# Rows of segments: one float32 product per tile in place of three bfloat16 products

**Trace summary.** How to read it: one execution, slowest core, us unless ns; L and a number is a source line. 1 busy time by engine, 2 the same in 40 slices (tenths; PEclk the granted TensorE clock), 3 DMA queues, 4 the chain that set the end, 5 groups by cost and what they waited for, 6 DMA issues and landing times.

```text
span 14443.5 us, 236206 instructions
## 1 busy us (share of the span) xinstructions
PE 7119.0 (49%) x82225; PEld 6798.2 (47%) x82226; DVE 6820.4 (47%) x7299; ACT 1165.9 (8%) x2448; POOL 8257.0 (57%) x8470
## 2 busy tenths in 40 slices
PE   2233332323352067897779978899622222222223
PEld 2232322222252067887778877788622222222223
DVE  6666555555532044788449864688311111111111
ACT  0000000000000022000222222100200000000000
POOL 5777777777745700463006610265277777777776
PEclk7666666666655556898559965799756555565565
DMA  3111111111110067433777768634311111111111
GB/s 84 63 63 63 63 63 63 63 63 63 62 32 1 1 209 236 141 115 113 234 231 231 231 185 235 183 115 110 77 20 19 20 20 20 20 20 20 20 20 24
DMA packets 991881, 1303.31 MB, mean 90 GB/s; under 512 B 208590, under 2 KB 793680, under 8 KB 989295
## 3 DMA queue, kind: packets, MB, share of 16 engines
q1 hardware_dynamic: 243496, 528.99, 12.2%
q0 software_dynamic: 317440, 452.07, 11.9%
q10 hardware_dynamic: 430848, 320.92, 7.4%
HBM read 875.88 MB, written 522.91 MB: 97 GB/s over the span
## 4 chain that ended last, share of the span: by engine, by line
POOL 45%; issue 22%; PE 21%; DVE 8%; DVEq 2%; SPq 0%; DMA 0%; ACT 0%; POOLq 0%; ACTq 0%
POOL sorted_attr L573 21%; POOL ov L625 21%; PE ps L1236 13%; PE ps L1268 5%; DVE ov L1060 5%; POOL zlo L591 3%; PE ps L1212 2%; DVE ov L1056 1%; DVE ov L1054 1%; PE ps L1332 1%; PE ps L1345 1%; DVEq L1027 1%; DVEq L1026 0%; SPq L418 0%; DVE accbuf L1043 0%
## 5 line engine op out<-in xcount | busy, mean ns | idle before, releaser
L625 POOL DMA_INDIRECT ov<-table,idx x3224 | 3087.2, 958 | 1218.2 <-issue 982.2
L573 POOL DMA_INDIRECT sorted_attr<-h,ov x3224 | 3114.5, 966 | 1027.1 <-issue 982.7
L608 POOL DMA_INDIRECT ov<-z,idxb x1488 | 1530.7, 1029 | 3347.7 <-issue 2729.4
L1281 PE MATMUL ps<-ov 128*48 128x112 f32 x6448 | 1160.1, 373 | 2922.4 <-DVE ov L1086 2922.4
L1281 PEld LDWEIGHTS ps<-ov 128*48 128x48 f32 x6448 | 1097.8, 191 | 2984.6 <-issue 2984.6
L1268 PE MATMUL ps<-ov 128*48 128x112 f32 x23808 | 2360.9, 260 | 222.7 <-DVE ov L1060 222.5
L1184 PE MATMUL ps<-ov,big 128*128 128x96 f32 x6448 | 1065.8, 346 | 2772.9 <-issue 1392.3
L1268 PEld LDWEIGHTS ps<-ov 128*48 128x48 f32 x23808 | 2278.2, 123 | 305.1 <-DVE ov L1060 189.6
L1236 PE MATMUL ps<-big,ov 125*128 x39168 | 1817.5, 211 | 1209.5 <-DVE ov L997 661.0
L1184 PEld LDWEIGHTS ps<-ov,big 128*128 128x128 f32 x6448 | 1047.6, 260 | 2781.4 <-issue 2781.4
L1236 PEld LDWEIGHTS ps<-big,ov 125*128 125x128 bf16 x39168 | 1693.3, 118 | 1333.7 <-issue 1308.2
(11 more groups left out here) (163 smaller groups left out, 4108.1 us busy)
## 6 DMA issues: line engine op xcount, KB each, us to landing
z<-ov ACTq DMA_DIRECT2D x816, 384.0 KB, 3.3
ov<-zlo SPq DMA_DIRECT2D x816, 256.0 KB, 4.1
sorted_attr<-nought SPq DMA_DIRECT2D x124, 768.0 KB, 7.1
ov<-sorted_attr SPq DMA_DIRECT2D x496, 192.0 KB, 3.0
h<-in_edge_attr_dram SPq DMA_DIRECT2D x123, 624.0 KB, 4.1
sorted_attr<-h,ov POOLq DMA_INDIRECT x3224, 2.1
ov<-table,idx POOLq DMA_INDIRECT x3224, 2.3
ov<-z,idxb POOLq DMA_INDIRECT x1488, 3.2
```

The costliest lines, as they stand in the source:

```text
L573: E_.indirect_dma_start(sorted_attr, bass.IndirectOffsetOnAxis(pos_i[:, q, c:c + 1], 0), attr_s[:, q, c, :], None).then_inc(attr_put[q], 16)
L608: E_.indirect_dma_start(rows[:, q, u].rearrange("p e f -> p (e f)"), None, z, bass.IndirectOffsetOnAxis(idxb[:, q, u:u + 1], 0)).then_inc( ...
L625: E_.indirect_dma_start(gath[:, b, q, c, :], None, table3, bass.IndirectOffsetOnAxis(idx3[:, b, q * H + c:q * H + c + 1], 0)).then_inc(gat ...
L1281: last = T.matmul(ps[0:D, B_AGG + b, 0:W], gath[:, b, q, c, :], hot3[:, q, c, :], start=(q == 0 and c == 0), stop=(q == 1 and c == H - 1))
```

**Starting point.**

| | before |
|---|---|
| time, median of 2 runs | 14442.58 us |
| profiled execution, its own time | 14445.24 us |
| its span in the trace | 14443.5 us |
| TensorE matmul busy | 7119.0 us (49%) |
| TensorE weight load busy | 6798.2 us (47%) |
| VectorE busy | 6820.4 us (47%) |
| ScalarE busy | 1165.9 us (8%) |
| GpSimd busy | 8257.0 us (57%) |
| DMA moved | 1303.31 MB, mean 90 GB/s |
| mean granted TensorE clock | 0.672 |
| L1236, products of the rows stages | x39168, 1817.5 us busy |
| L997, one-hots of the rows stages | x816, 1056.5 us busy |

**Computes.**

```python
h = relu(layernorm(x)); x = x + segment_sum(h[src] * edge_weight, dst)
h = relu(layernorm(x)); x = x + (1 + eps) * h + segment_sum(relu(h[src] + edge_attr), dst)
h = relu(layernorm(x)); x = x + relu(segment_sum(edge_weight * (h @ w)[src], dst) + b)
h = relu(layernorm(x)); x = x + relu(segment_sum(h2(h)[src, type] * edge_weight1, dst) + bias2)
```

**Modification.** The norm no longer writes `hs`. The one-hot is float32 instead of bfloat16, and each tile takes one float32 product with h itself. The offsets count in steps of D instead of 3 D. The one-hot buffers double in size, and `square` shares the space of the staging buffer `zst`.

```diff
@@ -58,7 +58,6 @@
 ZROWS = NG * GSEG
 QSEG = QUAD * GSEG
 TILES = GSEG * SEG // P
-PIECES = 3
 
 ROUND = 1.5 * 2 ** 23
 ROUND8 = 1.5 * 2 ** 26
@@ -166,10 +165,7 @@
                 return v.rearrange("p (a b c) -> p a b c", a=shape[0], b=shape[1])
             return v
 
-
-        hs = big[:, 0:HS_W].bitcast(BF16)
-        hs_v = hs.rearrange("p (i k f) -> p i k f", k=PIECES, f=D)
-        wd = carve(big, HS_W, NCH * 2 * COLS, NCH, 2 * COLS)
+        wd = carve(big, BIG0, NCH * 2 * COLS, NCH, 2 * COLS)
 
 
         EW = NCH * C
@@ -263,14 +259,14 @@
 
         o = DEEP * QSEG * SEG // 4
         lo8 = ov[:, 0:o].bitcast(U8).rearrange("p (s e) -> p s e", s=DEEP)
-        oh = ov[:, o:o + QSEG * SEG].bitcast(BF16).rearrange("p (s e) -> p s e", s=2)
-        o += QSEG * SEG
+        oh = ov[:, o:o + 2 * QSEG * SEG].rearrange("p (s e) -> p s e", s=2)
+        o += 2 * QSEG * SEG
         ZW = QUAD * TILES * D
         zst = carve(ov, o, DEEP * ZW, DEEP, ZW)
         o += DEEP * ZW
-        square = ov[:, o:o + GI * D]
-        piece = ov[:, o + GI * D:o + 2 * GI * D]
-        assert o + 2 * GI * D <= 9200
+
+        square = ov[:, o - DEEP * ZW:o - DEEP * ZW + GI * D]
+        assert o <= 9600
 
 
         o = 0
@@ -906,7 +901,7 @@
             dve.wait_ge(groups_done, 1)
             for k, (b, o) in enumerate(GROUP_AT):
                 n = min(BANK, NG - k * BANK)
-                V.tensor_scalar(tileoff[:, k * BANK:k * BANK + n], ps[0:1, b, o:o + n], float(PIECES * D), -float(PIECES * D),
+                V.tensor_scalar(tileoff[:, k * BANK:k * BANK + n], ps[0:1, b, o:o + n], float(D), -float(D),
                                 ALU.mult, ALU.add).then_inc(groups_ready, 1)
             dve.wait_ge(index_done, NCH)
             link(V.tensor_tensor(places, ps[:, 5, 0:NCH * UNITS].rearrange("p (j u) -> p j u", u=UNITS),
@@ -943,14 +938,6 @@
                     out=group(h, g), in0=group(h, g), scalar=0.0,
                     in1=stat[0:NP, 3, k % STATS, :].unsqueeze(2).to_broadcast([NP, GI, D]),
                     op0=ALU.max, op1=ALU.mult).then_inc(h_ready, 1)
-                if n < 3:
-                    dve.wait_ge(h_ready, k + 1)
-                    a, b, c = (hs_v[0:NP, g * GI:(g + 1) * GI, i, :] for i in range(PIECES))
-                    rest = piece[0:NP, :].rearrange("p (i f) -> p i f", f=D)
-                    link(V.tensor_copy(a, group(h, g)))
-                    link(V.tensor_tensor(rest, group(h, g), a, ALU.subtract))
-                    link(V.tensor_copy(b, rest))
-                    V.tensor_tensor(c, rest, b, ALU.subtract).then_inc(hs_ready, 1)
 
             def update_x(n, g):
 
@@ -1217,7 +1204,7 @@
 
 
             def rows_of(n):
-                pe.wait_ge(hs_ready, (n + 1) * GROUPS)
+                pe.wait_ge(h_ready, (n + 1) * GROUPS)
                 if n == 0:
                     pe.wait_ge(index_ready, 2)
 
@@ -1226,15 +1213,14 @@
                     need(pe, z_out, t + (n * NQ - 1))
                     tt = slice(t * QUAD, (t + 1) * QUAD) if isinstance(t, int) else bass.ds(t * QUAD, QUAD)
                     _, offs = nc.values_load_multi_w_load_instructions(
-                        tileoff[0:1, tt], engines=[pe.engine], min_val=0, max_val=(NI - 1) * PIECES * D,
+                        tileoff[0:1, tt], engines=[pe.engine], min_val=0, max_val=(NI - 1) * D,
                         skip_runtime_bounds_check_because="a bin is one of NI")
                     one_hot = oh[0:NP, s % 2, :].rearrange("p (g q a) -> p g a q", g=QUAD, a=TILES)
                     for g in range(QUAD):
                         for a in range(TILES):
                             c0 = (g % 2) * TILES * D + a * D
-                            for k in range(PIECES):
-                                last = T.matmul(ps[:, B_GROUP + 2 * (s % 2) + g // 2, c0:c0 + D], one_hot[:, g, a, :],
-                                                hs[0:NP, bass.ds(offs[g] + k * D, D)], start=(k == 0), stop=(k == PIECES - 1))
+                            last = T.matmul(ps[:, B_GROUP + 2 * (s % 2) + g // 2, c0:c0 + D], one_hot[:, g, a, :],
+                                            h[0:NP, bass.ds(offs[g], D)], start=True, stop=True)
                     last.then_inc(z_made, 1)
                 quads(pe, quad)
 
```

More of the change, by code:

```diff
@@ L134, in gnn @@
         h = sb("h", [P, NI * D])
-        HS_W = NI * PIECES * D // 2
-        big = sb("big", [P, HS_W + NCH * 2 * COLS])
+        BIG0 = 7200
+        big = sb("big", [P, BIG0 + NCH * 2 * COLS])
         segidx = sb("segidx", [P, NCH, UNITS], I32)
@@ L231, in gnn @@
         binb = h[:, 2 * C * D:2 * C * D + EW // 2].bitcast(BF16)
-        assert 2 * C * D + EW // 2 <= NI * D and C * P <= HS_W
-        ints = big[:, 0:HS_W].bitcast(I32)
+        assert 2 * C * D + EW // 2 <= NI * D and C * P <= BIG0
+        ints = big[:, 0:BIG0].bitcast(I32)
         segs = ov[0:NI, 0:NCH]
@@ L291, in gnn @@
         type3 = big[:, 3 * EW:4 * EW].bitcast(I32)
-        assert 4 * EW <= HS_W + NCH * 2 * COLS
+        assert 4 * EW <= BIG0 + NCH * 2 * COLS
         gath = ov[:, 0:2 * C * D].rearrange("p (b q c f) -> p b q c f", b=2, q=2, c=H)
@@ L353, in gnn @@
         var_ready, dev_ready, h_ready = sem("var_ready"), sem("dev_ready"), sem("h_ready")
-        hs_ready = sem("hs_ready")
         nodes_turned, x_updated = sem("nodes_turned"), sem("x_updated")
```

**Effect.** Run time went up by 26.1%.

The changed kernel takes 18218.08 us (median of 2 runs, 18217.5 to 18218.67) against 14442.58 us: 1.2613 times the time before, 95% interval 1.2583 to 1.2644, or 3775.5 us more.

The account below looks back on a forecast made before the run. The rows stages, on the path that sets the end, were to be held by TensorE's float32 weight loads: 14443 + 4138 (longer quads) - 36 (pieces gone) = 18545 us, 8 in 10 between 17600 and 19000; slower by over 2% 0.97.

Parts of the forecast that it names:

- What bounds the change: Three stages making the rows of segments: their time sets the end; 816 quads go from 2366 to 6504 us, +4138 us.
- The price of a record: Float32 products of the rows stages: 233 ns a record, 32 records or 7.47 us a quad, 48 moving columns hidden.
- The clock: TensorE in the rows stages: the float32 stream does not earn the full clock; granted 0.50.
- Its alternative: Rows stages at full clock: 100 ns a record, 3.8 us a quad, kernel about 15200 us; no separate chance given.
- The idle time in a quad: TensorE in the rows stages: some 0.5 us idle added to 7.47 us, making 7.97 us a quad.
- The stages before: Rows stages before the change: 2.90 us a quad, 2.26 busy and 0.64 idle, 2366 us over 816 quads.
- The norms: Second and third norm: two casts and two subtractions on VectorE go away, about -36 us over ten groups.
- The other side: Rows stages: 46 ns a record, DMA holding a quad at 2.7 us, kernel near 14280 us; within 2% had 0.02.

**Why the prediction was right, and which of its sizes missed.**

**What bounds the change.** The prediction said that the rows of segments are made in three stages whose time lies on the path that sets the end, so that a longer product is paid in full. It was: the three stages went from 2277 us to 6093.5 us. With two pauses for norms 35.5 us shorter and a first stage that began 6.2 us earlier this gives 3775 of the 3775.5 us by which the kernel got slower, from 14442.58 to 18218.08 us (ratio 1.2613, interval 1.2583 to 1.2644).

**The main cause.** Each float32 product stands in the trace as two records, and each record pays for a load of 128 float32 weight columns: 233.3 ns, where a bfloat16 record took 46 ns. A third of the products therefore cost 3.35 times TensorE's busy time, 6093.5 for 1817.5 us. That it is the weight load was shown from both sides: with half of the weight columns and the same moving columns a record took 119.6 ns and the kernel 15254 us, while two or three times the moving columns left it at 233 ns and 18172 and 18167 us. That it is the type and not the number of products was shown too: one bfloat16 product per tile in place of three, the number the changed kernel has, took the kernel from 14392 to 13570 us.

**The price of a record.** It was predicted at 233 ns, from float32 products elsewhere in the kernel that also read 128 weight columns at a step of four elements, and it measured 233.3. The Trainium skill, in "TensorE: Matmul & The Clock Gate", section "LDWEIGHTS (loading the stationary operand)", says that a load's time goes with the number of weight columns and not with the depth. The halved load agrees, and so do the loads with the same step over 101 and over 125 partitions, 233 ns each. By the figure in that section of the Trainium skill, columns / 1.2 ns, 128 columns would be 107 ns, an estimate. At the full clock and without a step the float32 records of the sort stage, earlier in the kernel before, come near it with 2.40 us for 24. In the stages of the change they measured 213 ns at the half clock without a step and 233 ns with it, and the measurement decides. The Trainium skill, in "TensorE: Matmul & The Clock Gate", section "Weight-path perf modes — Fast Weight Load (FWL) and DoubleRow", says that the fast load is on for 128 weights of a type other than float32. The trace agrees in this much, that bfloat16 records of 128 weight columns came every 46 ns, and float32 records of as many columns in this loop in 122.5 ns at the least.

**The clock.** The prediction said that such a stream does not earn the full clock, and it was granted 0.50 (1.2 GHz) for all of the first stage, with TensorE busy without a pause. Its alternative, though, was mis-sized: it put a record at 100 ns and the kernel at about 15200 us if the full clock came, from products whose weights lie in adjacent elements. With 144 moving columns the full clock (1.00, 2.4 GHz) did come, and the record stayed at 233.3 ns and the kernel at 18167 us, because the weights are every fourth element of the one-hot. Only with the step gone as well did the record fall, to 122.5 ns, and the kernel to 15284 us. The 144 moving columns may set this 122.5 ns, so the load alone at the full clock is not shown. For the products of the changed kernel itself the half clock costs nothing.

**The idle time in a quad, the step that missed by size.** A quad is the 16 tiles that one one-hot holds; there are 816. The prediction put 0.5 us of idle time behind the 7.47 us of a quad, 7.97 us in all, from the idle time between the bursts before, which its windows had at 0.64. It measured none: a quad takes 7.47 us, which is 6504 - 6093.5 = 410 us less over 816 quads. Before, 0.56 us stood between two bursts of 2.2 us, put down to issue; behind records of 233 ns the next quad's loads of offsets and its issue are no longer seen. That they run ahead while the queue drains was not tried by itself.

**The stages before.** A quad was put at 2.90 us, from windows that ran over the edges of the stages; inside them it is 2.79 us. This is 89 us the other way. The two together, 410 - 89 = 321 us, are the distance of 327 us between the 18545 us of the prediction and the 18218 us measured, but for the 6 us by which the first stage began earlier. The forecast time is thus closer than its terms: two misses partly cancel.

**The norms.** Two casts and two subtractions for each of ten groups were to give 36 us, and the two pauses became 35.5 us shorter. It holds norm by norm as well: the second norm's pause went from 47.1 to 29.4 us and the third's from 41.9 to 24.1, 18 us less each, where the pieces had taken 18.2.

**The other side.** The strongest way to no slowdown was a record of 46 ns with the DMA holding a quad at 2.7 us. Its sum, 14443 - 163 = 14280 us, also left out the 36 us of the pieces. The record did not come, and the DMA figure was wrong as well: in the run with one bfloat16 product a quad took 1.76 us, at 370 GB/s and not at the 231 of before. A DMA share of 0.78 in a stage that TensorE paces is not the floor. The quad of 2.79 us before was 2.23 us of TensorE's products and 0.56 us of idle time between bursts.

**What to carry to other kernels.**

Count a matmul by its weight load when the moving side is narrow: here one float32 product paid for its 128 weight columns in two records, and three bfloat16 products on the same one-hot together took 0.30 of its busy time. If float32 weights must be loaded, lay them out in adjacent elements and ask which clock the stream is granted; here the two were separate limits close to each other, and lifting one alone gave 522 us or nothing of the 2888 that both gave. An idle gap between short bursts is not a constant to be added to longer ones.

**What the runs showed of the hardware.**

- A load of float32 weights from every fourth element took 233.3 ns per record at granted clocks of 0.50 and 1.00 alike; from adjacent elements it took 213.2 ns at 0.50, and at most 122.5 ns at 1.00, where 144 moving columns may have set the record.
- 64 weight columns from every fourth element took 119.6 ns per record at 0.50, and 128 took 233.3.
- TensorE was busy for 790 of 790 us and granted 0.50, with 48 and with 96 moving columns per record; with 144 it was granted 1.00. In these runs a stream of products without a pause was thus no sign of the full clock.
- Moving columns were free behind the load of 233 ns: 48, 96 and 144 gave busy times of 6093.5, 6093.7 and 6094.0 us.
- VectorE's comparison of 2048 bytes took 1295 ns whether it wrote bfloat16 or float32.
- The same load and store traffic ran at 370 GB/s with a DMA share of 1.07, where the rows stage before the change showed 231 GB/s at 0.78.
